# Ring indices by bitwise AND instead of remainder in a graph network kernel's aggregation loop

## The chip, the cores and the metric

The kernel runs on one core of a Trainium2 chip. The metric is device time in microseconds (us) from launch to end: 4447.93 us as the median of three runs (4446.62 to 4452.56) of the kernel before.

## The reference

Four graph layers follow each other on 6250 nodes with 64 features and 200000 edges that are sorted by destination. What matters here is the first one, a relational attention layer, and that a plain sum over the edges comes again and again in layers two and three:

```python
Z = h @ W_shared.T
ze = he @ W_shared.T
a = Z[src] @ Wa_s.T + ze @ Wa_e.T + Z[dst] @ Wa_d.T
H_all = jnp.einsum('ni,rio->nro', h, W_rel)
msg = H_all[src, rel] * a
out = relu(segment_sum(msg, dst, num_segments=N_NODES))
# layer 2, twice: h = segment_sum(x[src], dst)
# layer 3, four times: a GCN convolution with the same edges
# layer 4: mean of edge_attr_48 by source node, then a three-layer perceptron
```

## The kernel before

The program has two large stages.

**First stage, edges one by one.** The 200000 edges are cut into chunks of 128. Nodes are taken in 391 groups of 16; a group's edges lie within six chunks (CG = 6), whose first one stands in a small table, `starts`. The stage loops over the groups, eight to a turn of the loop (48 turns, then 7 groups more), and on each engine a piece of code of its own does its part:

- GpSimd (POOL) gathers, per chunk, the 128 rows of `rel_table` that the chunk's edges name, by one indirect DMA (L704). Four chunks are a round; there are 391 rounds. The rows land in a ring of 64 slots, and POOL may be at most 13 rounds ahead of the group that TensorE has summed last.
- VectorE (DVE) makes, per group, one-hot matrices: six of 128x400 (`pair_hots`, L1371), four of 128x256 for the lower half of the source number into a second ring of 32 slots (`low_hots`, L1350), and the weights of the group's edges (L1375, L1380). Ahead of the weights it adds a term that came with POOL's gather (L1356, waits for `ring_in`). The one-hots of group g overwrite those of group g-2, so `pair_hots(g)` waits until TensorE has finished group g-2 (`summed`). It signals `hot_ready` after L1380. After every second group it also works on a ranking of other rows (L1387 to L1410), for which TensorE multiplies a `rank_block`; after the eighth group it ends the turn and looks up the next `starts` entry.
- TensorE (PE) runs `sum_group` per group: it loads `first` from `starts` into a register (L1820), waits for `hot_ready`, multiplies six times 400 and 384 columns of float16 (L1827, L1828), which counts the edges between node pairs into `bank`, and then six times 65 columns of float32 (L1832), which sums the messages. The last one signals `summed`. After every even group comes a `rank_block`.
- ScalarE (ACT) turns the counts into float8 and stores them as `adjacency` (L793 to L800), then signals `counts_read`; and it copies finished sums (L826).

The slots of both rings are found from `first + k` at run time: `lo_ring` in L1826 by `% LO_RING` (32), `ring` in L1833 by `% RING` (64). Each address is worked out by PE's sequencer, the small processor that reads PE's instructions one after the other, in registers, just ahead of the matmul that uses it. In the trace those are the records of PEldq: an `ALU_OP` is one register operation, a `FUSED_REGOPS` is one instruction that holds several. Of L1827 it held add, remainder, multiply, add, multiply, add (for k = 0 no first add), of L1828 add, multiply, add, of L1830 multiply, add, and of L1832 remainder, multiply, add, multiply, add.

**Second stage.** With the adjacency counts stored, layers two and three become dense products (L1911), six passes with small dense parts between. Beside them POOL sorts the rows of the last layer's edge attributes by indirect DMA: 64 DMAs of 128 rows at once behind its gathers (L712), then 1499 such DMAs (L730) in blocks of 32, each block after ACT and DVE have split it into three bfloat16 parts (L1264 on DVE; L862 to L873 on ACT, the last of them signals `l3_split`). From the third block on these splits are steps inside the dense passes. The second split starts when the 64 first DMAs have landed (L862), and DVE waits for the same landing ahead of L1530. The perceptron follows at the end.

Of the kernel before, what the change touches and what calls it, by code (L numbers as in the profile page):

```python
# [38 lines left out]
RING = 64  # L39
LO_RING = 32  # L40
# [23 lines left out]
TW = D + 1  # L64
# [43 lines left out]
def build(nc, A, out):  # L108
# [3 lines left out]
    with ctx:  # L112
# [173 lines left out]
        ring = ld_all[:, 0:RING * (TW + 1)].rearrange("p (c w) -> p c w", w=TW + 1)  # L286
# [19 lines left out]
        lo_ring = hid_T[:, at:at + LO_RING * P].bitcast(f16).rearrange("p (c f) -> p c f", c=LO_RING)  # L306
# [22 lines left out]
        def s(name):  # L329
            if name not in S:  # L330
                S[name] = sem(name)
            return S[name]
# [1376 lines left out]
        def _(pe):  # L1709
# [107 lines left out]
            def sum_group(g, q, tile):  # L1817

                first = pe.value_load(starts[0:1, bass.ds(g, 1)], min_val=0, max_val=NC)  # L1820
                pe.wait_ge(s("hot_ready"), g + 1)
                pe.wait_ge(s("counts_read"), g)
                b0, b1 = (bank[n] for n in count_bank[q % 2])
                w0 = HI * GN
                for k in range(CG):
                    low = lo_ring[:, bass.ds((first + k) % LO_RING, 1), :].rearrange("p a f -> p (a f)")  # L1826
                    pe.matmul(b0[:, 0:w0], low[:, 0:P], pair_hot[q % 2][:, k, 0:w0], start=k == 0, stop=k == CG - 1)  # L1827
                    pe.matmul(b1[:, 0:GW - w0], low[:, P:2 * P], pair_hot[q % 2][:, k, 0:GW - w0], start=k == 0, stop=k == CG - 1)  # L1828
                if q % 4 == 0:
                    pe.wait_ge(s("tile_copied"), tile * 2 + (q // 4 + 1))  # L1830
                for k in range(CG):
                    ins = pe.matmul(half_sums[q // 4][:, q % 4 * TW:(q % 4 + 1) * TW], weights[q % 2][:, k, :],  # L1832
                                    ring[:, bass.ds((first + k) % RING, 1), 1:TW + 1].rearrange("p a w -> p (a w)"),  # L1833
                                    start=k == 0, stop=k == CG - 1)
                ins.then_inc(s("summed"), 1)

# [10 lines left out]
            with pe.If(flag1):  # L1847
# [26 lines left out]
                with pe.Fori(0, NG // TG) as b:  # L1874
                    for q in range(TG):
                        sum_group(b * TG + q, q, b)
                        if q % 2 == 0:
                            rank_block(b, q // 2)
                for g in range(NG // TG * TG, NG):
                    sum_group(g, g % TG, NG // TG)  # L1880
                    if g % 2 == 0:
                        rank_block(NSB, g % TG // 2)
# [193 lines left out]
```

## Time and profile before

| | |
|---|---|
| median of 3 runs | 4447.93 us (4446.62 to 4452.56) |
| the profiled execution's own time | 4446.62 us |
| its span, first to last instruction | 4444.9 us |
| PE matmul busy | 2887.7 us (65%) |
| PE weight load busy | 1659.4 us (37%) |
| DVE busy | 2715.2 us (61%) |
| ACT busy | 1517.9 us (34%) |
| POOL busy | 3059.8 us (69%) |
| mean granted TensorE clock | 0.841 |

The span is 1.7 us shorter than the execution's own time. Busy shares are averages over both stages. Register, wait and branch records of a sequencer count as no engine's busy time.

### The profile page before, as it was taken

The numbers are of one execution on the slowest core, as the hardware profiler recorded it, in microseconds if no ns is written. First come the engines' busy times: TensorE is split into PE (matmuls) and PEld (weight loads), VectorE is DVE, ScalarE is ACT, GpSimd is POOL, SyncE is SP. The second block draws the span as 40 slices with busy tenths as digits, with TensorE's granted clock in tenths as the row PEclk, the third lists the DMA queues.
The fourth block names the chain that finished last, engine by engine and source line by source line (L and its number), as shares of the span: only waits on it lengthen the run. The fifth ranks groups of instructions, "written<-read, shape, count | busy, mean of one in ns | idle before, by whom it ended". The sixth has DMA issues, their size and how long they took to land.

```text
span 4444.9 us, 79651 instructions
## 1 busy us (share of the span) xinstructions
PE 2887.7 (65%) x18243; PEld 1659.4 (37%) x18244; DVE 2715.2 (61%) x9772; ACT 1517.9 (34%) x3741; POOL 3059.8 (69%) x3186
## 2 busy tenths in 40 slices
PE   4477777777777777777707766185685765672556
PEld 2144444444444444444403333032332333331454
DVE  5488888888898889888852221511414113218778
ACT  2234444434444444444412221122122121124881
POOL 2277777777777777777777777777577776677650
PEclk9698989998998899989958888598598885885778
DMA  5554444444444444444327766276086770664764
GB/s 180 154 128 104 109 104 103 105 105 105 105 110 104 100 108 107 103 105 109 72 90 224 251 206 220 67 256 211 22 268 197 229 233 25 212 222 137 232 215 116
DMA packets 599825, 650.57 MB, mean 146 GB/s; under 512 B 422854, under 2 KB 435892, under 8 KB 593429
## 3 DMA queue, kind: packets, MB, share of 16 engines
q1 hardware_dynamic: 382453, 463.07, 33.9%
q0 software_dynamic: 100064, 110.65, 12.2%
q10 hardware_dynamic: 117184, 75.50, 5.7%
q8 instruction: 41, 0.67, 0.1%
q14 instruction: 83, 0.68, 0.0%
HBM read 453.58 MB, written 192.06 MB: 145 GB/s over the span
## 4 chain that ended last, share of the span: by engine, by line
POOL 27%; issue 10%; DVE 6%; PE 5%; DMA 1%; ACT 1%; DVEq 0%; POOLq 0%; ACTq 0%; SPq 0%
POOL l_sorted L730 26%; DVE hid_T L1652 2%; POOL l_sorted L712 1%; PE bank L1961 1%; PE bank L1967 1%; PE bank L2029 1%; DMA ld_all<-l_sorted 1%; ACT work L939 0%; DVE G L1520 0%; DVE hid_T L1655 0%; PE bank L2001 0%; DVE G L1556 0%; PE bank L2007 0%; PE bank L2015 0%; PE bank L1911 0%
## 5 line engine op out<-in xcount | busy, mean ns | idle before, releaser
L730 POOL DMA_INDIRECT l_sorted<-arena,l_pos x1499 | 1466.1, 978 | 586.0 <-issue 455.0
L704 POOL DMA_INDIRECT ld_all<-rel_table,rel_and_z x1564 | 1493.3, 955 | 510.1 <-issue 410.3
L1827 PE MATMUL bank<-hid_T 128*128 128x400 f16 x2346 | 853.7, 364 | 531.6 <-DVE arena L1380 483.3
L1828 PE MATMUL bank<-hid_T 128*128 128x384 f16 x2346 | 834.1, 356 | 0.0
L1371 DVE TENSOR_SCALAR hid_T<-count_key,hid_T 128x400 f16<-128x400 int16 x2346 | 624.1, 334 | 11.6 <-PE bank L1832 5.0
L1911 PE MATMUL bank<-ld_all 128*128 128x512 fp8e4 (+1 forms) x1950 | 473.7, 407 | 213.4 <-DMA ld_all<-adjacency 140.3
L793 ACT CAST ld_all<-bank 128x400 fp8e4<-128x400 f32 x391 | 192.3, 492 | 1084.7 <-DMA adjacency<-ld_all 824.5
L1827 PEld LDWEIGHTS bank<-hid_T 128*128 x2346 | 239.4, 102 | 781.4 <-issue 622.0
L1911 PE MATMUL bank<-rel_and_z,ld_all 128*128 128x512 fp8e4 (+1 forms) x1872 | 409.3, 377 | 74.9 <-DMA rel_and_z<-adjacency 74.7
L1832 PE MATMUL bank<-ld_all,arena 128*32 x4692 | 398.6, 232 | 0.0
L1911 PEld LDWEIGHTS bank<-ld_all 128*128 128x128 f16 x1950 | 197.4, 107 | 466.1 <-issue 307.5
L1832 PEld LDWEIGHTS bank<-ld_all,arena 128*32 128x32 f32 x4692 | 312.2, 114 | 143.7 <-issue 122.8
L1313 DVE COPY accT<-bank 128x512 f32<-128x512 f32 (+1 forms) x78 | 51.2, 656 | 505.4 <-PE bank L1911 505.4
L1350 DVE TENSOR_SCALAR hid_T<-io,arena 128x256 f16<-128x256 f16 x1564 | 357.4, 301 | 0.1
L1828 PEld LDWEIGHTS bank<-hid_T 128*128 x2346 | 241.6, 103 | 132.7 <-issue 49.0
L1911 PEld LDWEIGHTS bank<-rel_and_z,ld_all 128*128 128x128 f16 x1872 | 178.4, 101 | 301.2 <-issue 116.5
L908 ACT COPY G<-bank 128x256 f32<-128x256 f32 (+1 forms) x78 | 27.9, 358 | 633.4 <-PE bank L1920 625.8
L796 ACT ACTIVATE ld_all<-bank,minus_max 128x400 f16<-128x400 f32 x391 | 238.1, 609 | 0.0
L2029 PE MATMUL bank<-ld_all,hid_T 128*128 128x145 bf16 x1188 | 115.7, 268 | 178.2 <-ACT hid_T L989 81.6
L797 ACT ACTIVATE ld_all<-bank,minus_max 128x384 f16<-128x384 f32 x391 | 230.9, 591 | 0.0
L1264 DVE TENSOR_TENSOR src_f<-src_f,bank 128x512 f32<-128x512 f32 x96 | 60.2, 682 | 220.7 <-ACT arena L850 220.6
L794 ACT CAST ld_all<-bank 128x384 fp8e4<-128x384 f32 x391 | 189.6, 485 | 0.0
(302 smaller groups left out, 4228.6 us busy)
## 6 DMA issues: line engine op xcount, KB each, us to landing
ld_all<-adjacency SPq DMA_DIRECT2D x72, 1600.0 KB
rel_and_z<-adjacency SPq DMA_DIRECT2D x72, 1600.0 KB, 9.5
l_sorted<-zeros SPq DMA_DIRECT2D x151, 424.0 KB
arena<-in_edge_attr SPq DMA_DIRECT2D x195, 256.0 KB
adjacency<-ld_all ACTq DMA_DIRECT2D x391, 100.0 KB
ld_all<-l_sorted SPq DMA_DIRECT2D x33, 1095.0 KB, 6.5
rel_table<-ld_all SPq DMA_DIRECT2D x49, 520.0 KB, 3.6
ld_all<-rel_table,rel_and_z POOLq DMA_INDIRECT x1564
```

The lines of the kernel that those rows point to most:

```text
L704: pool.indirect_dma_start(ring[:, c % RING, 0:TW], None, rel_table, bass.IndirectOffsetOnAxis(ap=rel_i[:, c:c + 1], axis=0)).then_inc(s(f" ...
L730: pool.indirect_dma_start(l3_sorted, bass.IndirectOffsetOnAxis(ap=l3_pos[0:parts, n * SB_K + k:n * SB_K + k + 1], axis=0), rows16[q][0:par ...
L793: act.copy(count_stage[:, 0:w0], b0[:, 0:w0], saturate=False)
L794: act.copy(count_stage[:, w0:GW], b1[:, 0:GW - w0], saturate=False)
L796: act.activation(over_junk[:, 0:w0], b0[:, 0:w0], ACT.Relu, bias=minus_max[:], accum_out=over[:, bass.ds(g * 2, 1)])
L797: act.activation(over_junk[:, w0:GW], b1[:, 0:GW - w0], ACT.Relu, bias=minus_max[:], accum_out=over[:, bass.ds(g * 2 + 1, 1)]).then_inc(s( ...
L1350: v.tensor_scalar(lo_ring[:, q * K + k, :], io256[:], lo_in[:, k0 + k:k0 + k + 1], None, ALU.is_equal)
L1371: v.tensor_scalar(pair_hot[q % 2][:, k, :], count_key[:], pair_in[q % 2][:, k:k + 1], None, ALU.is_equal)
L1827: pe.matmul(b0[:, 0:w0], low[:, 0:P], pair_hot[q % 2][:, k, 0:w0], start=k == 0, stop=k == CG - 1)
L1828: pe.matmul(b1[:, 0:GW - w0], low[:, P:2 * P], pair_hot[q % 2][:, k, 0:GW - w0], start=k == 0, stop=k == CG - 1)
L1832: ins = pe.matmul(half_sums[q // 4][:, q % 4 * TW:(q % 4 + 1) * TW], weights[q % 2][:, k, :], ring[:, bass.ds((first + k) % RING, 1), 1:TW ...
L1911: ins = pe.matmul(bank[slot][:, 0:n * GN].rearrange("p (g d) -> p g d", d=GN), x16[:, t, :], a_half[side][:, 0:n, t // 2 * GN:(t // 2 + 1) ...
```

## The change

Both ring sizes are powers of two, so that the remainder equals a bitwise AND with the size less one. The two remainders in `sum_group` become ANDs:

```diff
                 for k in range(CG):
-                    low = lo_ring[:, bass.ds((first + k) % LO_RING, 1), :].rearrange("p a f -> p (a f)")
+                    low = lo_ring[:, bass.ds((first + k) & (LO_RING - 1), 1), :].rearrange("p a f -> p (a f)")
                     pe.matmul(b0[:, 0:w0], low[:, 0:P], pair_hot[q % 2][:, k, 0:w0], start=k == 0, stop=k == CG - 1)
                     pe.matmul(b1[:, 0:GW - w0], low[:, P:2 * P], pair_hot[q % 2][:, k, 0:GW - w0], start=k == 0, stop=k == CG - 1)
...
                 for k in range(CG):
                     ins = pe.matmul(half_sums[q // 4][:, q % 4 * TW:(q % 4 + 1) * TW], weights[q % 2][:, k, :],
-                                    ring[:, bass.ds((first + k) % RING, 1), 1:TW + 1].rearrange("p a w -> p (a w)"),
+                                    ring[:, bass.ds((first + k) & (RING - 1), 1), 1:TW + 1].rearrange("p a w -> p (a w)"),
                                     start=k == 0, stop=k == CG - 1)
```

```order
L1821 REGISTER_ALU
L1827 ISA
L1827 MATMUL bank<-hid_T 128x400
L1828 ISA
L1828 MATMUL bank<-hid_T 128x384
L1827 ISA
L1827 MATMUL bank<-hid_T 128x400
L1828 ISA
L1828 MATMUL bank<-hid_T 128x384
```

The same place after the change:

```order
L1821 REGISTER_ALU
L1827 REGISTER_ALU
L1827 ISA
L1827 MATMUL bank<-hid_T 128x400
L1828 ISA
L1828 MATMUL bank<-hid_T 128x384
L1827 REGISTER_ALU x2
L1827 ISA
L1827 MATMUL bank<-hid_T 128x400
L1828 ISA
L1828 MATMUL bank<-hid_T 128x384
```

For k = 0 one single instruction comes in ahead of the fused one (the AND, which now carries the wait for `hot_ready`), for k = 1 to 5 two (the add and the AND). The fused one of L1827 keeps multiply, add, multiply, add; that of L1828 is as it was.

The second place is the float32 part of a group, where half a tile's sums begin. Before:

```order
L1830 ISA
L1832 ISA
L1832 MATMUL bank<-ld_all,arena 32x65
L1832 ISA
L1832 MATMUL bank<-ld_all,arena 32x65
```

And after the change:

```order
L1830 ISA
L1832 REGISTER_ALU
L1832 ISA
L1832 MATMUL bank<-ld_all,arena 32x65
L1832 REGISTER_ALU
L1832 ISA
L1832 MATMUL bank<-ld_all,arena 32x65
```

Each of the six gets one AND, and its fused instruction loses the remainder. That is 17 single instructions more in each group, with no matmul moved. The other engines' programs are the same.

## Rows read from the trace of the kernel before

**Rows 1.** The page's first part: busy time, share, instructions of each engine.
```profile
PE 2887.7 (65%) x18243; PEld 1659.4 (37%) x18244; DVE 2715.2 (61%) x9772; ACT 1517.9 (34%) x3741; POOL 3059.8 (69%) x3186
```

**Rows 2.** First stage: length, busy us per engine, granted clock, DMA share, GB/s.
```profile
200.00:2222.00 2022.00, 1486.60 (x11142) 903.36 (x11143) 1774.36 (x6992) 822.57 (x2437) 1508.37 (x1580) 0.91 0.46 105
```

**Rows 3.** Waits from 230 to 2220 us: us in total, times, longest.
```profile
DVE rel_and_z L1356 <- DMA ld_all<-rel_table,rel_and_z: 72.0, 47, 3.6
...
DVE hid_T L1371 <- PE bank L1832: 5.0, 15, 0.5
...
POOL ld_all L704 <- PE bank L1832: 4.9, 16, 0.3
```

**Rows 4.** POOL's gather: all of L704 (ns min/median/max), and one of its timeline.
```profile
L704 POOL DMA_INDIRECT ld_all<-rel_table,rel_and_z x1564: 939/944/1328, 201.9 to 2201.1; - x196
...
1001.36 0.94 POOL L704 DMA_INDIRECT ld_all<-rel_table,rel_and_z  x1 [0.30 <-issue]
```

**Rows 5.** Single lines, all groups: duration ns min/median/max, first and last start.
```profile
L1827 PEldq FUSED_REGOPS  x2346: 92/106/127, 225.4 to 2220.4; - x196
...
L1828 PEldq FUSED_REGOPS  x2346: 51/51/67, 225.7 to 2220.6; - x196
...
L1832 PE MATMUL bank<-ld_all,arena x4692: 217/220/317, 229.7 to 2221.8; 128*32 x196
...
L1832 PEldq FUSED_REGOPS  x2346: 88/90/102, 227.6 to 2221.6; - x196
...
L1830 PEldq FUSED_REGOPS  x48: 42/42/42, 227.5 to 2153.2; - x48
...
L1821 PEldq ALU_OP  x384: 32/32/42, 202.7 to 2183.8; - x192
...
L1820 PEldq FUSED_REGOPS  x727: 37/151/151, 202.4 to 2218.4; - x182
L1820 PEldq TENSOR_LOAD <-starts x391: 296/304/1062, 201.5 to 2218.0; - x196
L1820 PEldq SEQ_ASSERT  x391: 18/18/18, 202.6 to 2218.6; - x196
...
L1874 PEldq COMPARE_BRANCH  x48: 76/213/247, 267.8 to 2188.0; - x48
```

**Rows 6.** PE's weight loads inside one group, clock 1.0: start, length.
```profile
1000.43 0.10 PEld L1828 LDWEIGHTS bank<-hid_T 128*128 x1
1000.62 0.10 PEld L1827 LDWEIGHTS bank<-hid_T 128*128 x1
1000.75 0.10 PEld L1828 LDWEIGHTS bank<-hid_T 128*128 x1
```

**Rows 7.** One group's head, 1010.7 to 1012 us; then one load at 993 us.
```profile
L1820 PEldq TENSOR_LOAD <-starts x1: 298/298/298, 1010.9 to 1010.9; - x1
...
L1822 PEldq EVENT_SEMAPHORE  x1: 51/51/51, 1011.6 to 1011.6; - x1
...
L1827 PEldq FUSED_REGOPS  x1: 105/105/105, 1011.8 to 1011.8; - x1
...
L1820 PEldq TENSOR_LOAD <-starts x1: 517/517/517, 993.5 to 993.5; - x1
```

**Rows 8.** The end of a loop turn, timeline of DVE and PE.
```profile
999.98 0.56 DVE L1397 TENSOR_REDUCE l_rank<-bank 128x8 f32<-128x392 f32 x1
...
1002.94 1.69 DVE L1371 TENSOR_SCALAR hid_T<-count_key,hid_T 128x400 f16<-128x400 int16 x6
...
1006.43 0.51 PE L1827 MATMUL bank<-hid_T 128*128 128x400 f16 x1 [3.70 <-DVE arena L1380]
```

**Rows 9.** The hand-over to the second stage, timeline of DVE, ACT and POOL.
```profile
2286.48 0.22 DVE L1530 MEMSET arena<- 128x32 bf16 x2 [18.67 <-DMA l_sorted<-ld_all,l_pos]
...
2360.94 1.47 ACT L873 COPY arena<-dst_first 128x1536 bf16<-128x1536 bf16 x1 [10.13 <-DVE dst_first L1264]
...
2368.29 0.97 POOL L730 DMA_INDIRECT l_sorted<-arena,l_pos  x1 [0.30 <-issue]
```

## The prediction

> **What bounds the kernel now.** I read the page's busy shares first, then the first stage's window, its waits, POOL's gathers, PE's sequencer records by line, and last the hand-over to the second stage. The change touches only the first stage, where PE runs the 391 groups. The page shows POOL with the largest share, 69%, ahead of PE with 65% [rows 1]. In the stage, 2022 us long, DVE is busy 1774 us, POOL 1508, PE 1487 [rows 2]. Busy time does not say who sets the pace. The waits do: DVE waited 72 us for POOL's gathers, but only 5.0 us for PE's sums, and POOL waited 4.9 us for PE [rows 3]. POOL's gathers follow each other without a rest: 0.94 us and 0.30 before the next, start to start 1.24 [rows 4]. That pause is issue, no wait. 1564 gathers from 201.9 to 2201.1 us are 1.279 each, so 5.11 us to a round of four, and a round goes with a group [rows 4]. The groups need just this: from 229.7 to 2221.8 us there are 390 steps, 5.11 each [rows 5]. POOL sets the pace of the stage; PE and DVE follow it with some time to spare. The question is how much PE has to spare, and for that its sequencer counts, not its matmuls.
>
> **The sequencer's time in a group before.** The records give durations: 106 ns for the fused instruction of L1827, 51 for L1828, 90 for L1832 [rows 5]. After each, the sequencer takes more time that no record shows. In the full-clock group the weight load of L1828 stands 0.13 us behind that of L1827, and that of L1827 0.19 behind that of L1828 [rows 6]. 0.13 less 51 ns is 78 ns, and 0.19 less 106 is 80: the fused instruction's own tail and the hand-over of a weight load and a matmul. I take 78. Without a matmul behind it the tail is shorter. From the start of a TENSOR_LOAD to the start of the next L1827 record are 0.9 us (0.8 to 1.0 by the rounding) [rows 7]. Between lie the load (298 ns), a fused instruction of three comparisons (151), an assertion (18), an ALU_OP (32) and the wait record (51) [rows 5, 7]. That is 0.55 us of records and 0.35 of tails over five, 70 ns; with the ends of the rounding 50 to 90. Since 78 holds a matmul's hand-over too and is no lower bound, I take 60 ns, which makes a single register operation 32 + 60 = 92 ns from start to start, with 82 and 110 as ends.
>
> A group then holds its sequencer for a head of 0.95 us (two fused instructions, the load, assertion, ALU_OP and wait, 0.59 us of records and six tails), for six pairs of 106 + 78 and 51 + 78 ns, that is 1.88 us, and for six times 90 + 78 ns of L1832, 1.01 us: 3.84 us. Over eight groups come on top: four rank blocks with two ALU_OPs and a wait record each (0.09, 0.11 and 0.14 us with nine matmuls behind), 1.36; twice one operation of L1830, 0.2; the loop's branch, 213 ns and an ALU_OP with their tails [rows 5], 0.37; and loads of `starts` that take 0.52 us instead of 0.30 [rows 5, 7], two in eight by my estimate, 0.5. These 2.4 us are 0.30 per group. So 4.14 us of 5.11: one microsecond free.
>
> **What the change adds.** A member of a fused instruction costs 9 ns (two members 42, three 51), so the four that remain of L1827 and L1832 cost 60 ns [rows 5]; the removed remainder saves 30 ns in L1832 and about as much in L1827, and the removed add 13 to 16. For k = 0 the group pays 92 - 33 = 59 ns; for k = 1 to 5 it pays 2 x 92 - 46 = 138 ns, 0.69 us; for L1832 six times 92 - 30 = 62 ns, 0.37 us. That is 1.12 us per group. The new pair takes 184 + 60 + 78 + 129 = 451 ns of the sequencer, against (400 + 384) / 2.4 GHz = 327 ns of the array at the full clock: the matmuls no longer hide the addresses. A half-clock group, 654 ns a pair, would still hide them, but the stage stands at 0.91 of the clock [rows 2], so few groups are.
>
> 4.14 + 1.12 = 5.26 us per group is more than POOL's 5.11. **PE's sequencer becomes the bound.** Behind it waits DVE, which can be no more than two groups ahead, and behind `summed` ACT. One more term comes from the turn of the loop. The last rank block of a turn stands behind group 6 on PE; only then can DVE run L1397, and from its start to L1371 are 2.96 us, to PE's next first matmul 6.45 us [rows 8]. PE meanwhile has two heads, group 7 and the branch to do, 0.95 + 4.01 + 0.37 + 0.95 less the 0.5 that the array trails: 5.8 us. The rest of 0.7 us is a wait, 48 times, 34 us. The stage is then 391 x 5.26 + 34 = 2091 us, against 1996 now (225.4 to 2221.8 [rows 5]). **It ends 95 us later.** POOL is held up by its 13-round limit for part of it, which changes nothing in this sum: PE is what ends last.
>
> **What of it reaches the end.** At the hand-over DVE waited 18.7 us for POOL's 64 first moves [rows 9]; that wait goes first. POOL's third block could start at 2368.3, its split was ready at 2360.94 + 1.47 = 2362.4: 5.9 us spare [rows 9]. From there POOL's moves run without a rest until far into the second stage, so what they start late they end late. 95 - 18.7 - 5.9 = 70 us. The profiled execution took 4446.6 us, 1.3 below the median, so I count from the median: 4448 + 70 = 4518 us.
>
> The bounds. Each 10 ns on the 17 operations is 0.17 us per group, 66 us. With 85 ns for one, the stage grows by 49 us and the end moves by 25; with 82 it would be 5. With 100 ns it is 148 and 123, and with 110 the end would move by 190, which I hold for unlikely since the tails of 78 ns already include a matmul's hand-over. A four-member instruction at 56 ns takes 19 us off. Without the slow loads the end moves by 45.
>
> A page of the Trainium skill, Perfetto Trace Analysis, section Per-instruction lifecycle (Sequencer-only Instruction), says that the profile reports only the execution of such an instruction; fetch, decode and the step to the next lie outside. The rows agree, with 60 to 80 ns of unseen time behind 32 to 106 ns of record. By durations alone the change would cost 17 x 32 ns less the shorter fused ones, 0.1 us per group, and the time would be 4448 us.
>
> **The rivals.** A: the change stays hidden. It needs a pitch of the single operations at or below 80 ns, or a smaller share of slow loads, so that PE stays below 5.11 us. For it speaks that DVE waited only 5.0 us for PE; against it the 0.35 us of tails in one head. Then the time is 4448 us, up to 4455 with a longer last group. The same page, section Identifying the Most-Contended Engine, says to take the engine with the highest occupancy as the one to improve; here that is POOL, and by it PE's addresses would cost nothing. The waits of the kernel before agree with it [rows 3]. 13%.
>
> B: a partial slip, 4457 to 4485 us, with a pitch near 85 ns: 15%.
>
> C: PE and DVE lock. If DVE cannot prepare a group while PE works off the other, for instance because ACT's release of the counts comes later as well, a group takes 5.6 us: the stage grows by 390 x 0.49 = 190 us, and the end by 165, 4613 us. The one-hots' two buffers speak against it: DVE needs 3.2 to 3.8 us from L1371 to L1380. 6%.
>
> D: faster. PE's idle times at the turn, 3.70 us before a half-clock matmul [rows 8], shrink when PE is busier, and the clock then stays at its higher level. That pays once a half-clock group is what DVE waits for. All that DVE waited for PE is 5.0 us [rows 3], so it would be 4443 us at best, and decides only if the slower addresses cost nothing: 2%.
>
> My forecast, 4486 to 4575 us, has the other 64%. **The range** that I give is 4457 to 4575 us: it takes in B, and leaves out A, C and D. A measurement of this kernel can tell 0.2%, 9 us, from no change. Slower by more has forecast, B and C, 0.85; no change 0.13; faster 0.02.
>
> **What would show it.** In the profile of the changed kernel, the pitch of L1827's weight loads in a full-clock group is 0.45 us instead of 0.32; if it is 0.33 or less, the price of a single operation is wrong. L1832's last start is near 2317 us instead of 2221.8, DVE's wait for PE at L1371 is near 100 us instead of 5.0, and DVE's wait for POOL at L1356 is nearly gone. POOL's L704 shows waits for `summed` beyond 1 us late in the stage. DVE's wait of 18.7 us ahead of L1530 is gone. L730's last start moves by as much as the whole time. If the stage slips by 95 us but the end by less than 50, the hand-over step is wrong, and a reserve in the second stage took it up.

## The result and the profile after

The changed kernel takes 4528.47 us in the median (4527.56 to 4529.73, four runs) against 4447.98 us (4446.62 to 4452.56): a ratio of 1.0181, with an interval of 1.0167 to 1.0196. It is 80 us slower. The forecast was 4518 us, 70 slower, in a range of 4457 to 4575 us.

The first recorded execution of the changed kernel has a span of 6109.1 us, while its other executions took 4528 to 4531 us. The rows of after below therefore come from a second recorded execution of the unaltered kernel (after_again, span 4530.4 us). Beside it stands a second one of the kernel before (before_again, span 4450.3 us), taken on the same chip.

The page of after_again: its first part, and the head of the chain that ended last.

```profile
PE 3210.9 (71%) x18243; PEld 1660.1 (37%) x18244; DVE 2721.3 (60%) x9772; ACT 1508.3 (33%) x3741; POOL 3073.5 (68%) x3186
...
PE 32%; POOL 22%; issue 13%; DVE 10%; DMA 3%; ACT 2%; DVEq 1%; SPq 0%; POOLq 0%; ACTq 0%
POOL l_sorted L730 22%; PE bank L1827 10%; PE bank L1832 7%; PE bank L1828 6%; PE bank L1911 2%; DVE hid_T L1652 2%; PE bank L1961 1%; DMA ld_all<-l_sorted 1%; PE bank L1967 1%; PE bank L2029 1%; PE bank L1858 1%; DVE hid_T L1371 1%; DMA ld_all<-adjacency 1%; DVE hid_T L1350 1%; PE bank L1867 1%
```

The number of matmuls is that of [rows 1]. The chain of work that ended last now runs through PE: it holds 32% of the span, and the three lines of `sum_group` alone 23%.

The single lines of after_again, duration in ns (min/median/max), first and last start in us:

```profile
L1827 PEldq ALU_OP  x4301: 32/36/36, 225.5 to 2328.0; - x196
L1827 PEldq FUSED_REGOPS  x2346: 55/55/60, 225.6 to 2328.1; - x196
L1832 PE MATMUL bank<-ld_all,arena x4692: 217/222/318, 229.6 to 2329.8; 128*32 x196
L1832 PEldq ALU_OP  x2346: 32/32/36, 228.4 to 2329.5; - x196
L1832 PEldq FUSED_REGOPS  x2346: 55/55/60, 228.5 to 2329.6; - x196
L704 POOL DMA_INDIRECT ld_all<-rel_table,rel_and_z x1564: 939/947/1322, 201.9 to 2260.0; - x196
L730 POOL DMA_INDIRECT l_sorted<-arena,l_pos x1499: 903/972/2880, 2361.8 to 4419.8; - x188
```

The same lines of the kernel before, second recording:

```profile
L704 POOL DMA_INDIRECT ld_all<-rel_table,rel_and_z x1564: 939/947/1349, 202.0 to 2201.3; - x196
L730 POOL DMA_INDIRECT l_sorted<-arena,l_pos x1499: 903/972/1402, 2285.5 to 4336.8; - x188
L1832 PE MATMUL bank<-ld_all,arena x4692: 217/220/317, 229.6 to 2222.0; 128*32 x196
```

The 4301 + 2346 single operations are 11 and 6 per group, 391 times. The first stage ends with L1832's last start: 2222.0 became 2329.8, 107.8 us later. The last move of L730 went from 4336.8 to 4419.8, 83.0 us later. So the hand-over took up 24.8 us of the delay, and behind L730 only 3 more went (the spans differ by 80.1).

How much PE had to spare before is told by its own wait for the one-hots, in the kernel before from 230 to 2220 us (total us, times, longest):

```profile
PE bank L1827 <- DVE arena L1380: 459.5, 273, 4.5
```

The waits of after_again from 230 to 2320 us, to be read against this line and [rows 3]:

```profile
PE bank L1827 <- DVE arena L1380: 98.0, 49, 2.9
DVE hid_T L1371 <- PE bank L1832: 94.5, 171, 1.9
DVE l_rank L1397 <- PE bank L1871: 78.7, 48, 1.7
...
POOL ld_all L704 <- PE bank L1832: 37.8, 36, 2.1
...
DVE rel_and_z L1356 <- DMA ld_all<-rel_table,rel_and_z: 4.8, 2, 3.7
```

The two waits changed places: DVE's for POOL fell from 72.0 to 4.8 us, DVE's for PE rose from 5.0 to 94.5. PE's wait for DVE fell from 459.5 to 98.0 us; 49 waits are left, about one for each of the 48 loop turns.

The pitch (the time from start to start) of the weight loads in a full-clock group of after_again, beside [rows 6]:

```profile
1010.24 0.10 PEld L1827 LDWEIGHTS bank<-hid_T 128*128 x1 [0.23 <-issue]
1010.37 0.10 PEld L1828 LDWEIGHTS bank<-hid_T 128*128 x1
1010.70 0.10 PEld L1827 LDWEIGHTS bank<-hid_T 128*128 x1 [0.23 <-issue]
1010.83 0.10 PEld L1828 LDWEIGHTS bank<-hid_T 128*128 x1
1011.16 0.10 PEld L1827 LDWEIGHTS bank<-hid_T 128*128 x1 [0.24 <-issue]
```

From L1827 to L1827 are 0.46 us instead of 0.32, and the pair of L1827 and L1828 is still 0.13 apart. The time was added ahead of L1827's matmul, where the two single operations stand. PE's loads wait there for "issue" only, which means for nothing of another engine that the profile shows.

### The profile page after: what moved, and what is told of

Same layout as the page of the kernel before. It is cut to its first block, busy times and chain, and to the rows that moved or that the text cites. A ratio compares the mean times of both kernels' runs of the same rounds, so it can differ in the third digit from the quotient of the medians.

```text
span 6109.1 us, 86298 instructions
## 1 busy us (share of the span) xinstructions
PE 3539.3 (58%) x18243; PEld 1786.5 (29%) x18244; DVE 2693.7 (44%) x9772; ACT 1506.8 (25%) x3741; POOL 3104.2 (51%) x3186
## 4 chain that ended last, share of the span: by engine, by line
PE 38%; another core or an unknown queue 21%; issue 19%; DVE 11%; DMA 7%; ACT 2%; DVEq 1%; SPq 1%; POOL 0%; ACTq 0%; POOLq 0%
PE bank L1827 10%; PE bank L1828 7%; PE bank L1832 7%; PE bank L1911 7%; DMA ld_all<-adjacency 3%; DMA rel_table<-ld_all 2%; DVE hid_T L1652 2%; DMA rel_and_z<-adjacency 1%; DVE hid_T L1371 1%; PE bank L2029 1%; PE bank L1858 1%; DVE hid_T L1350 1%; PE bank L1961 1%; PE bank L1967 1%
## 5 line engine op out<-in xcount | busy, mean ns | idle before, releaser
L730 POOL DMA_INDIRECT l_sorted<-arena,l_pos x1499 | 1467.7, 979 | 1538.6 <-ACT arena L873 1057.8
L704 POOL DMA_INDIRECT ld_all<-rel_table,rel_and_z x1564 | 1537.4, 983 | 1158.3 <-remote 450.8
L1827 PE MATMUL bank<-hid_T 128*128 128x400 f16 x2346 | 974.6, 415 | 668.5 <-issue 549.4
L1828 PE MATMUL bank<-hid_T 128*128 128x384 f16 x2346 | 948.3, 404 | 28.7 <-issue 28.2
L1911 PE MATMUL bank<-rel_and_z,ld_all 128*128 128x512 fp8e4 (+1 forms) x1872 | 523.7, 419 | 524.7 <-issue 471.5
L1911 PE MATMUL bank<-ld_all 128*128 128x512 fp8e4 (+1 forms) x1950 | 504.6, 419 | 333.1 <-DMA ld_all<-adjacency 147.1
L1832 PE MATMUL bank<-ld_all,arena 128*32 x4692 | 519.6, 247 | 164.1 <-issue 163.3
L1827 PEld LDWEIGHTS bank<-hid_T 128*128 x2346 | 257.1, 110 | 1149.4 <-issue 1145.0
L1832 PEld LDWEIGHTS bank<-ld_all,arena 128*32 128x32 f32 x4692 | 350.5, 122 | 413.2 <-issue 343.0
L1828 PEld LDWEIGHTS bank<-hid_T 128*128 x2346 | 265.2, 113 | 203.6 <-issue 132.9
L2029 PEld LDWEIGHTS bank<-ld_all,hid_T 128*128 128x128 bf16 x1188 | 110.5, 122 | 276.5 <-issue 276.4
L1264 DVE TENSOR_TENSOR dst_f<-dst_f,bank 128x512 f32<-128x512 f32 x96 | 60.3, 683 | 290.6 <-ACT arena L850 227.6
```

The costliest lines, as they stand in the source:

```text
L704: pool.indirect_dma_start(ring[:, c % RING, 0:TW], None, rel_table, bass.IndirectOffsetOnAxis(ap=rel_i[:, c:c + 1], axis=0)).then_inc(s(f" ...
L730: pool.indirect_dma_start(l3_sorted, bass.IndirectOffsetOnAxis(ap=l3_pos[0:parts, n * SB_K + k:n * SB_K + k + 1], axis=0), rows16[q][0:par ...
L1911: ins = pe.matmul(bank[slot][:, 0:n * GN].rearrange("p (g d) -> p g d", d=GN), x16[:, t, :], a_half[side][:, 0:n, t // 2 * GN:(t // 2 + 1) ...
L2029: ins = pe.matmul(bank[n % 3][:, 0:KEY], node_hot[n % 2][:, k, :], sorted_in[n % 3][:, k, 0:KEY], start=k == 0, stop=k == CAPC[gen] - 1)
```

## The experiments

All times are medians. The ratio is against runs of the kernel before on the same chip. The last two columns are of one recorded execution each. ring_only, lo_only, dose6 and narrow ran on another chip than half3 and the three with "again", and the two delays on a third one, so these columns differ by some us between chips as well.

| kernel | single operations per group | time, us | before, us | ratio, 95% interval | L1832's last start | L730's last start |
|---|---|---|---|---|---|---|
| before_again | 0 | 4452.87 | 4453.56 | 1.0000 (0.9989 to 1.0010) | 2222.0 | 4336.8 |
| ring_only | 6 | 4457.92 | 4455.20 | 1.0004 (0.9995 to 1.0014) | 2231.5 | 4348.7 |
| lo_only | 11 | 4446.77 | 4455.20 | 0.9978 (0.9968 to 0.9988) | 2229.1 | 4335.8 |
| lo_again | 11 | 4447.71 | 4453.56 | 0.9984 (0.9975 to 0.9993) | 2229.3 | 4332.5 |
| half3 | 14 | 4488.65 | 4453.56 | 1.0079 (1.0066 to 1.0093) | 2289.7 | 4381.6 |
| after_again | 17 | 4531.87 | 4453.56 | 1.0175 (1.0161 to 1.0189) | 2329.8 | 4419.8 |
| dose6 | 23 | 4738.60 | 4455.20 | 1.0640 (1.0622 to 1.0658) | 2537.3 | 4622.3 |
| narrow | 17 | 4553.51 | 4455.20 | 1.0224 (1.0207 to 1.0241) | 2352.0 | 4441.1 |
| delay15 | 0 | 4445.48 | 4447.55 | 0.9996 (0.9987 to 1.0006) | 2220.7 | 4333.4 |
| delay95 | 0 | 4517.63 | 4447.55 | 1.0158 (1.0141 to 1.0175) | 2220.3 | 4401.2 |

**Half of the change at a time: lo_only and ring_only.** The first keeps the remainder at L1833, the second at L1826.

```
lo_only:
-  low = lo_ring[:, bass.ds((first + k) % LO_RING, 1), :]...
+  low = lo_ring[:, bass.ds((first + k) & (LO_RING - 1), 1), :]...
ring_only:
-  ring[:, bass.ds((first + k) % RING, 1), 1:TW + 1]...
+  ring[:, bass.ds((first + k) & (RING - 1), 1), 1:TW + 1]...
```

> Only the first index (L1826) is masked; L1833 keeps its remainder. That is 11 of the 17 single operations, one for k = 0 and two for each of k = 1 to 5. Theory (PE's sequencer holds 4.14 us per group before, and costs nothing until it passes POOL's 5.11 us): 4.14 + 0.06 + 5 x 0.138 = 4.89 us per group, still hidden, so 4448 us, at most 4453. Rival L (every added operation costs its share of the whole, 80.5 us over 17): 11/17 x 80.5 = 52 us, 4500 us. Rival D (the first sums hold DVE and PE locked to each other, so that it is the addresses among the wide matmuls that cost): nearly all of the loss is here, 4520 us or more.

> Only the second index (L1833) is masked; L1826 keeps its remainder: 6 of the 17 single operations. Theory (threshold at POOL's pace): 4.14 + 0.37 = 4.51 us per group, hidden, 4448 us. Rival L (share of the whole): 6/17 x 80.5 = 28 us, 4476 us. Rival E (the six small matmuls come last in a group and are waited for by DVE, ACT and POOL through one semaphore, so that their addresses alone are on the path): 4520 us or more.

Neither half costs anything: -8 us with 11 operations, and 2.7 us, inside the interval, with 6. Together they cost 80. The shares of 52 and 28 us (rival L) and both rivals that put the whole loss into one half are refuted. A threshold remains: up to it, PE's spare time takes the operations up.

lo_only stands right at this threshold. Its sequencer was held 4.99 us per group (4.89 were expected) and waited 53 us ahead of its groups, nearly all at the loop turns: 5.13 us per group, against 5.11 for POOL. Its waits from 230 to 2220 us:

```profile
PE bank L1827 <- DVE arena L1380: 70.5, 30, 3.3
...
DVE hid_T L1371 <- PE bank L1832: 17.7, 56, 0.5
...
DVE rel_and_z L1356 <- DMA ld_all<-rel_table,rel_and_z: 3.9, 2, 2.8
```

DVE's wait for POOL is as low as in the changed kernel, although no time is lost. So the fall of this wait does not tell by itself that time is lost; that PE delays the others is told by DVE's and POOL's waits for L1832. The stage itself ends 7 us later in lo_only and lo_again than in before_again, which does not reach the end.

**More operations and fewer: dose6 and half3.** The one adds a second mask that changes no value, the other takes three masks back.

```
dose6:  bass.ds(((first + k) & (RING - 1)) & (2 * RING - 1), 1)
half3:  bass.ds((first + k) & (RING - 1) if k < 3 else (first + k) % RING, 1)
```

> The changed kernel with six more single operations per group, a second mask that changes no value, in the address of each of L1832's six matmuls: 23 instead of 17. Theory (beyond the threshold each operation costs its start-to-start time, 92 ns): 6 x 92 ns x 391 = 216 us on the changed kernel's 4528, 4744 us; with 82 ns 4720, with 110 ns 4786. Rival R (an operation costs only its recorded 32 ns): 75 us, 4603 us. Rival H (the small matmuls' addresses are hidden by matmuls still in the array): less than 50 us, below 4578 us.

> The changed kernel with the mask of L1833 for k = 0 to 2 only, the remainder for k = 3 to 5: 14 instead of 17 single operations. Theory (each operation beyond the threshold counts by itself, here 62 ns net): 3 x 62 ns x 391 = 73 us below 4528, 4456 us, a stage whose PE and POOL need the same. Rival N (the loss comes as a step when PE falls behind POOL, since DVE and PE then lock): 4500 us or more. Rival L (share of the whole, 80.5 us over 17, from the first one on): 4514 us.

dose6 took 4738.6 us, five below the 4744 of the theory, and far from 4603 and 4578. L1832 of dose6 and of half3, and the waits of dose6 from 230 to 2540 us:

```profile
L1832 PE MATMUL bank<-ld_all,arena x4692: 217/222/318, 228.7 to 2537.3; 128*32 x196
...
DVE hid_T L1371 <- PE bank L1832: 298.2, 242, 2.2
POOL ld_all L704 <- PE bank L1832: 293.1, 268, 1.8
...
PE bank L1827 <- DVE arena L1380: 65.6, 47, 1.7
```

```profile
L1832 PE MATMUL bank<-ld_all,arena x4692: 217/222/317, 228.0 to 2289.7; 128*32 x196
```

The stage of dose6 ends 207.5 us after that of after_again: 88 ns for each of the 2346 operations that were added. DVE and POOL wait three and eight times as long for L1832.

half3 missed its forecast: 4488.7 us, not 4456. It lies between the kernels, so there is no step as rival N has it, but three operations fewer gave back 40.1 us of stage (2329.8 to 2289.7), 34 ns each, instead of 62. Two reasons are in the records. From start to start, a group's first three remainders after single operations take 188, 180 and 168 ns against 226 for a mask and its fused rest, so that 142 ns are saved and not 186; over the whole group PE's sequencer goes from 5.29 to 5.17 us, 120 ns. And the sequencer's waits at the loop turns grow by 7 us, 38 to 45, since PE's own work there is shorter and hides less of the turn's path. Without rounding, the group is 0.117 us shorter, and 389 x 0.117 - 7 = 38.5 us, of 40.1 measured. The same counts in dose6 with the other sign. The group grows by 0.614 us: the six sums with their operations take 0.572 us more, 95 ns for an operation, and most of the rest is in loads of `starts`, 56 of 390 over 0.4 us instead of 4. The waits shrink from 38 to 7 us: 389 x 0.614 - 31 = 208 us, of 207.5 measured.

**The array: narrow.** For k = 1 to 4 the matmuls lose 208 columns each, the addresses stay. The kernel leaves out part of the edge counts.

```
+  cut = 208 if 0 < k < CG - 1 else 0
-  pe.matmul(b0[:, 0:w0], low[:, 0:P], pair_hot[q % 2][:, k, 0:w0], ...)
-  pe.matmul(b1[:, 0:GW - w0], low[:, P:2 * P], pair_hot[q % 2][:, k, 0:GW - w0], ...)
+  pe.matmul(b0[:, 0:w0 - cut], low[:, 0:P], pair_hot[q % 2][:, k, 0:w0 - cut], ...)
+  pe.matmul(b1[:, 0:GW - w0 - cut], low[:, P:2 * P], pair_hot[q % 2][:, k, 0:GW - w0 - cut], ...)
```

> The changed kernel with the matmuls of L1827 and L1828 for k = 1 to 4 each 208 columns narrower (192 and 176 instead of 400 and 384); it leaves out part of the edge counts. The register operations are all there. At 2.4 GHz this takes 8 x 208 / 2.4 GHz = 0.69 us per group off the array. Theory (PE is bound by its sequencer, 451 ns a pair against 327 ns of the array): nearly unchanged, 4528 us, down to 4505 us by what the array trails at a loop's turn and in half-clock groups. Rival M (the array is what makes PE late, the addresses only open gaps): up to 0.69 us per group less, the change's loss goes, 4450 us.

In this kernel the lines from there on stand one lower (L1827 is L1828). Shown are this line's matmul and the loads beside it, DVE's wait for the rank blocks from 230 to 2345 us, and then the stretch from 200 to 2222 us (length, then busy us of PE, PEld, DVE, ACT and POOL, granted clock, DMA share, GB/s):

```profile
L1828 PE MATMUL bank<-hid_T x2346: 243/254/513, 224.4 to 2350.4; 128*128 128x400 f16 x196
...
1000.44 0.10 PEld L1828 LDWEIGHTS bank<-hid_T 128*128 x1 [0.23 <-issue]
1000.57 0.10 PEld L1829 LDWEIGHTS bank<-hid_T 128*128 x1
1000.90 0.10 PEld L1828 LDWEIGHTS bank<-hid_T 128*128 x1 [0.23 <-issue]
...
DVE l_rank L1397 <- PE bank L1872: 94.4, 47, 2.6
...
200.00:2222.00 2022.00, 1628.20 (x10456) 903.79 (x10457) 1682.48 (x6595) 762.76 (x2287) 1460.65 (x1520) 0.87 0.42 101
```

The same stretch in after_again:

```profile
200.00:2222.00 2022.00, 1716.34 (x10565) 855.73 (x10566) 1699.58 (x6669) 771.40 (x2312) 1472.25 (x1535) 0.96 0.45 102
```

With matmuls of 254 instead of 341 ns (median) the pitch stays at 0.46 us: the addresses set it, not the array. Rival M is refuted. But the kernel did not stay at 4528 either, it took 4553.5. The group takes its sequencer as long as before, 5.29 us; its waits at the loop turns are 62 us instead of 38, and that is the difference. The granted clock of the stage is 0.87 instead of 0.96, and the rank blocks' nine matmuls, which DVE waits for at the turn, have a mean of 273 ns instead of 237 with the same columns. DVE's wait for them is 94.4 us instead of 78.7, about 16 of the 24 us. That the lighter matmuls let the clock fall fits these rows; it was not tested apart.

**The hand-over: delay15 and delay95.** The kernel before, with DVE held up between the stages; in each the reduction is linked so many times more.

```
+  for _ in range(1 + 15):          # delay95: 1 + 95
       link(v.tensor_reduce(over_sum[:], over, axis=AX.X, op=ALU.add))
```

> The kernel before, with 15 more of the reduction of L1473 (1.00 us from start to start, 0.97 recorded) linked one behind the other on DVE between the first stage and its flag: the first stage ends as before, what follows it on DVE starts 15 us later. Theory (the hand-over hides 18.7 us of DVE's wait and 5.9 us ahead of POOL's third block): nothing reaches the end, 4448 us. Rival P (a late first stage is passed on whole): 4463 us.

> The kernel before, with 95 more of the same reduction, 95 us. Theory: 95 - 18.7 - 5.9 = 70 us reach the end, 4518 us. Rival P (passed on whole): 4543 us. Rival S (a reserve in the second stage takes up more): below 4495 us.

DVE's timeline of delay95 (start, length, what), and POOL's at its third block:

```profile
2231.47 96.13 DVE L1474 TENSOR_REDUCE over_sum<-ld_all 128x1 f32<-128x782 f32 x96 [8.89 <-DMA cnt<-work]
...
2362.28 0.22 DVE L1531 MEMSET arena<- 128x32 bf16 x2
...
2435.78 0.97 POOL L730 DMA_INDIRECT l_sorted<-arena,l_pos  x1 [2.05 <-ACT arena L873]
```

15 us of delay vanish (-2 us, inside the interval), 95 us arrive as 70.1 in the median. Both terms of [rows 9] are seen: the wait of 18.67 us ahead of the MEMSET (here L1531) is gone, and POOL's third block, 67.5 us later than there, now waits for the split of ACT, which had been 5.9 us early.

**Once more, unaltered: after_again, lo_again, before_again.**

> The changed kernel once more, unaltered: its first profiled execution took 6109 us where its timed runs took 4528, so its stretches can't be laid beside those of before. Theory (PE's sequencer at 5.26 us per group, and 34 us of waits at 48 loop turns): time 4528 us, span of the profiled execution the same; L1832's last start near 2317 us, at most 2330, a pitch of 0.45 us between L1827's weight loads, about 100 us of DVE's waits for PE at L1371, and L730 80 us later than before from its first start to its last. Rival M (array): a pitch of 0.33 us. Rival K (the hand-over takes more than 24.6 us, the stage slips more): L1832's last start above 2340 us. If the long execution is this kernel's own way, the profile is long again.

> The kernel with only L1826 masked once more, to see whether its gain of 0.2% stands. Theory (11 single operations are hidden, and those 9 us are the spread between executions): within 0.1% of the kernel before. Rival G (the gain is real: the granted clock of the first stage was 0.98 instead of 0.91 and POOL's gathers had fewer of the long pauses): 4438 us, 0.2% below before, and POOL's last L704 again 5 to 13 us earlier than in the kernel before of the same chip.

> The kernel before, unaltered, for a profile from the same chip as the other three: POOL's last start of L704 near 2201 us, L730 from 2285 to 4336 us, a clock of 0.91 in the first stage, and no difference in time. Rival G of the run beside it wants its L704 to end later than there.

after_again gave the rows of the first section. Its stage ended at 2329.8 us, at the edge of what the theory allowed (2330), and L730 began 76.3 and ended 83.0 us later, where 80 were expected throughout. The very long execution did not come back. What stretched it stays open; dose6 has more instructions (88644 against 86298) and its recorded span is 4732.9 us, so their number alone does not do it.

lo_again missed its forecast of no difference. It was again faster, by 0.16%, and the interval leaves out no change; with lo_only these are two comparisons, 0.22% and 0.16%. POOL ends its gathers at 2195.8 us instead of 2201.3, and 4 of the 5 us are still there at L730's end (the spans differ by 10, the rest lies behind it):

```profile
L704 POOL DMA_INDIRECT ld_all<-rel_table,rel_and_z x1564: 938/944/1175, 201.4 to 2195.8; - x196
L730 POOL DMA_INDIRECT l_sorted<-arena,l_pos x1499: 902/969/1435, 2280.4 to 4332.5; - x188
```

Of the gathers 10 took over 1.1 us, against 18 in before_again. All kernels with the AND at L1826 have few of them (5 to 10), and those with the remainder there more (before 21, before_again 18, ring_only 28). The granted clock from 200 to 2222 us goes along: 0.97 in lo_only and 0.95 in lo_again against 0.92 in before_again and 0.91 in ring_only. What causes what was not tested. One half of the change alone is the better kernel, by some 6 to 8 us.

## Why the prediction was right, step by step

- **Who set the pace.** POOL's 5.11 us per group were the bound, and PE had room. lo_only shows it: 11 more operations for no time, and then the room was used up.
- **The price of one single operation.** Taken as 92 ns from start to start. In after_again's records the median is 93 ns at L1832 and 97 at L1827 (a record of 36 instead of 32 ns), so that 61 ns are unseen behind each, where 60 were taken. One reading on the way was off: 0.19 us less 106 ns is 84 ns, not 80. The records of L1827 in the kernel before stand 184 ns ahead of the next, so the 78 that were taken hold.
- **The price of the change.** 138 ns were expected for the pair of k = 1 to 5: the records give 2 x 97 + 133 - 184 = 143. For L1832 62 were expected: 93 + 133 - 168 = 58. With k = 0, whose 59 ns became 97 + 134 - 184 = 47, this is 47 + 5 x 143 + 6 x 58 = 1.11 us per group, as against 1.12 (the four-member rest has a record of 55 ns, where 60 were taken).
- **The group's length.** 5.26 us expected. From one TENSOR_LOAD of L1820 to the next, 389 groups of after_again have a mean of 5.385; less the waits around L1822 it is 5.29. With 1.11 for the change, the base is 4.18 rather than 4.14. It can't be read directly: in the kernel before the same count gives 4.38, with waits in the rank blocks that are no work of PE. 391 x 5.29 + 38 us of waits at the turns are 2106 us, and the stage measured 2104, where 2091 were forecast. The small miss hides two larger ones of opposite sign. In the kernel before, the six pairs took 1.96 us and not 1.88, and the six sums 1.04 and not 1.01: 0.11 us per group too little. And the slow loads of `starts`, in the sum with 0.06 us per group, were nearly gone: 125 of 390 loads took over 0.4 us before, 4 of 390 in after_again. Why they went is not shown. That these two nearly cancel is luck.
- **The loop's turn.** 34 us expected over 48 turns. PE's sequencer waited 38 us in all, at the first group of each turn. The array shows it as the 49 waits of L1827 for L1380. In dose6, with longer groups, it waited 7 us: the turn's path is then hidden by PE's own work, as the step says.
- **POOL's late end.** Its last gather is 58.7 us later, PE's last sum 107.8. POOL was held up only in part and it changed nothing in the sum.
- **The hand-over.** 24.6 us were expected to be taken up, 24.8 were. The timeline of after_again at both places:

```profile
2376.05 0.22 DVE L1530 MEMSET arena<- 128x32 bf16 x2
...
2448.35 1.47 ACT L873 COPY arena<-dst_first 128x1536 bf16<-128x1536 bf16 x1 [11.03 <-DVE dst_first L1264]
...
2450.64 0.97 POOL L730 DMA_INDIRECT l_sorted<-arena,l_pos  x1 [3.04 <-ACT arena L873]
```

Against [rows 9] the MEMSET has no wait ahead of it and comes 89.6 us later; 107.8 - 18.7 = 89.1. POOL's third block comes 82.35 us later, and it waits for ACT. From there to the end of the moves little changes: the last one comes 83.0 us later.
- **The rivals.** A (hidden) and B (a pitch near 85 ns) fall with the 93 to 97 ns. C (PE and DVE locked, 5.6 us per group) falls with the 5.29 and with half3, where the loss is not a step. D needed the clock: it was 0.96 instead of 0.91, but DVE waited more for PE, not less. That a kernel whose addresses are hidden can be faster was seen in lo_only, with POOL's gathers as the place and not, as D had it, DVE's wait for PE, which rose there to 17.7 us.

Two rules of the Trainium skill were weighed, both of its page Perfetto Trace Analysis. The section on the lifecycle of a sequencer-only instruction says that only its execution is reported; the trace agrees with 32 ns of record in a pitch of 93, and the sum by durations alone, 4448 us, missed the time by 80. The section Identifying the Most-Contended Engine has the engine with the highest occupancy improved first. In the kernel before that is POOL, 69% busy, and its gathers did set the pace of the first stage. But to read from it that PE's addresses are free, as rival A did, failed: 17 operations per group that no busy share contains made PE the one that sets the pace, and cost 80 us. In after_again PE stands at 71% and POOL at 68%, with PE's weight loads at 37% before and after.

What missed: the size by 10 us, by the base of 4.14 us where 4.18 came out, with two larger misses inside it. Behind the prediction the forecasts for half3 (33 us too low) and narrow (25 too low) missed. Both took a single number, the price of an operation or of a column, where the turn's wait moved with it; in half3 the remainders behind single operations were slower as well.

## What to carry to other kernels

Count how long an engine's sequencer is held in a step, with the unseen time behind each record, and compare it with the pace of the whole. In this kernel 11 added register operations per group were free, and beyond the threshold six more cost 88 ns each (dose6), nearly their full pitch of 93. Two edits that are free alone can be dear together, so price them jointly. And before a delay is taken at face value, read the idle time of the next hand-over: it is taken off once.

## What the runs showed of the hardware

- A single register operation of PE's sequencer cost 93 to 97 ns from start to start though its record is 32 to 36 ns; in a fused one the remainder took 35 ns (L1832's record was 90 ns with it and is 55 without). The mask that isn't fused costs nearly three times the remainder that is.
- L1832's fused instruction with a remainder takes 168 ns from start to start in the kernel before, where such ones follow each other, but the first two behind single operations take 188 and 180 (half3).
- With the operations at L1827 the granted clock from 200 to 2222 us was 0.95 to 0.97 (lo_only, lo_again, half3, after_again) instead of 0.91 or 0.92 (before, before_again). PE had waited for DVE 280 times for 470 us in all in before_again, against 31 times and 70 us in lo_again. With matmuls that were 208 columns narrower the clock was 0.87, and the kernel took 25 us longer than the changed one, though the array had less to do.
- One recorded execution of the changed kernel took 6109 us, 35% more than its others, and single sequencer records in it were up to 1.4 us long where they are 36 ns otherwise. A span like this is to be laid beside the other times of the kernel before a row of it is used.
